# The last expert stage on chosen pairs only: 39 slots of 256 gathered rows in place of eight experts for every row

### What does this kernel compute?

```python
x = x + _L1_ffn_ref(_layernorm(x), router_w, gate_w, gate_b, up_w, up_b, down_w, down_b)
# with xf the 4096 normalised rows, D_MODEL, D_FF, N_EXPERTS, TOP_K = 128, 256, 8, 2
probs = softmax(xf @ router_w.T)
topv, topi = top_k(probs, 2)
probs = probs * mask_of(topi);  probs = probs / (probs.sum(-1, keepdims=True) + 1e-09)
g = einsum('nd,edf->nef', xf, gate_w) + gate_b
u = einsum('nd,edf->nef', xf, up_w) + up_b
expert_out = einsum('nef,efd->ned', silu(g) * u, down_w) + down_b
y = einsum('ne,ned->nd', probs, expert_out)
```

### What does the change do?

The last stage computes only the chosen pairs of row and expert. A table `xs` in HBM has a span of 4096 rows for each expert; it is filled with blank rows early, from the SP queue, and the weights of each expert are packed there into one block (`wpack`). For each group, VectorE writes every normalised row twice (once for each choice, with a code and a weight), picks the two experts with small linked operations, gets ranks by products with a triangular matrix, and GpSimd scatters the rows by indirect DMAs of 128 rows. VectorE then makes two tables: the expert and the first row of each of 39 slots. A slot loads the packed block and a run of 256 rows, computes one expert in plain float32, and scatters its weighted results by two indirect DMAs into `ys`, which is read back in two halves, added to `x_sb` and stored in four parts.

```diff
+SH = 2
+ST = SH * P
+SLOTS = 2 * SPAN // ST + E - 1
+NB = 6
+ROW = C + 2
+BLANK = 2 * G
+ROWS = E * SPAN + E * ST
+LOADS = 2
 ...
 @block.sync
+            filled = xs.rearrange("(p n) c -> p (n c)", p=P)
+            for i in range(ROWS // P // BLANK):
+                sp.dma_start(filled[:, i * BLANK * ROW:(i + 1) * BLANK * ROW], blank[:, :]).then_inc(f_filled, 16)
 ...
-            with sp.Fori(0, GROUPS) as g:
-                sp.wait_ge(f_acc, (E + 1) * (g + 1))
-                sp.dma_start(out[:, bass.ds(g * G, G), :],
-                             xt(g * G, G).rearrange("p (t c) -> p t c", c=C)).then_inc(stored, 16)
+            def slot_weights(at, b):
+                e = sp.value_load(tab_e[0:1, bass.ds(at, 1)], min_val=0, max_val=E - 1)
+                sp.dma_start(wrow[b], wpack[bass.ds(e * P, P), :]).then_inc(s_in[b], 16)
+            def slot_rows(at, b):
+                row = sp.value_load(tab_row[0:1, bass.ds(at, 1)], min_val=0, max_val=ROWS - ST)
+                sp.dma_start(xr[b][:, :, :], xs[bass.ds(row, ST), :].rearrange("(p j) c -> p j c", p=P)).then_inc(s_in[b], 16)
+            def sp_slot(t, c):
+                sp.wait_ge(s_y, NB * t + c + 1)
+                slot_rows(NB * t + c + NB, c)
+                slot_weights(NB * t + c + NB, c)
 ...
+            for i in range(OUTS):
+                for k, dst in enumerate((y1_sb, y2_sb)):
+                    sp.dma_start(dst[:, i * OT * C:(i + 1) * OT * C].rearrange("p (t c) -> p t c", c=C),
+                                 results[:, k, i * OT:(i + 1) * OT, :]).then_inc(o_in[i], 16)
 ...
 @block.gpsimd
+            for c in range(GROUPS):
+                b = c % 3
+                pool.wait_ge(f_dest, c + 1)
+                for j in range(2 * G):
+                    nc.gpsimd.indirect_dma_start(
+                        xs, bass.IndirectOffsetOnAxis(ap=xs_row[b][:, j:j + 1], axis=0),
+                        rowbuf[b][:, j * ROW:(j + 1) * ROW], None).then_inc(f_xs[b], 16)
+            def pool_slot(u):
+                b = u % NB
+                pool.wait_ge(s_y, u + 1)
+                for j in range(SH):
+                    nc.gpsimd.indirect_dma_start(
+                        ys, bass.IndirectOffsetOnAxis(ap=ys_row[b][:, j:j + 1], axis=0),
+                        ysl[b][:, j, :], None, bounds_check=2 * SPAN - 1, oob_is_err=False).then_inc(s_out[b], 16)
 ...
 @block.vector
+            rows_of(0)
+            for c in range(GROUPS):
+                chosen_pair(c)
+                if c + 1 < GROUPS:
+                    rows_of(c + 1)
+                addressed(c)
 ...
 @block.tensor
-                for i in range(2):
-                    chunk = slice((i * E * FC + k) * P, (i * E * FC + k + 1) * P)
-                    mm(bank[k % 2][i][:, :], w_hi[:, chunk], hi, start=True, stop=False)
-                    mm(bank[k % 2][i][:, :], w_hi[:, chunk], lo, start=False, stop=False)
-                    ins = mm(bank[k % 2][i][:, :], w_lo[:, chunk], hi, start=False, stop=True)
+            def slot_turned(u):
+                pe.wait_ge(s_in[u % NB], 16 * LOADS * (u // NB + 1))
+                if u >= 2:
+                    pe.wait_ge(s_xT, u - 1)
+                for j in range(SH):
+                    ins = nc.tensor.transpose(T_ps[u % 2][:, j * P:(j + 1) * P], xr[u % NB][:, j, 0:C], ident_ap)
+                ins.then_inc(s_turned, 1)
+            def slot_gate_up(u):
+                pe.wait_ge(s_xT, u + 1)
+                for f in range(FC):
+                    if u >= 2:
+                        pe.wait_ge(s_h, FC * (u - 2) + f + 1)
+                    for i in range(2):
+                        ins = mm(gu_ps(u, f)[:, i, :], wgu[u % NB][:, i, f, :], xTs[u % 2][:, :], start=True, stop=True)
+                    ins.then_inc(s_gu, 1)
+            def slot_down(u):
+                if u >= 2:
+                    pe.wait_ge(s_y, u - 1)
+                pe.wait_ge(s_h, FC * (u + 1))
+                for j in range(SH):
+                    for f in range(FC):
+                        ins = mm(bank[1][u % 2][:, j * C:(j + 1) * C], hs[u % 2][:, f, j * P:(j + 1) * P], wdn[u % NB][:, f, :],
+                                 start=(f == 0), stop=(f == FC - 1))
+                ins.then_inc(s_down, 1)
```

More of the change, by code:

```diff
@@ L11 @@
 U8 = mybir.dt.uint8
+U32 = mybir.dt.uint32
+I32 = mybir.dt.int32
 AX_X = mybir.AxisListType.X
@@ L35 @@
 FC = 2
+SPAN = TILES * P
+SH = 2
[5 more added lines that the diff above has]
+ROWS = E * SPAN + E * ST
+SKIP = 1e6
+OUTS = 4
+LOADS = 2
+GU, DN, BG, BD = 0, 2 * FC * P, 3 * FC * P, 3 * FC * P + 2 * FC
+WROW = BD + C
 CHUNKS = 4
@@ L70, in perceiver_kernel @@
         wide = [quad[:, 2 * s:2 * s + 2, :] for s in range(2)]
[L75 to L81, removed]
+        ctx_sb = sb("ctx_sb", [P, B * CC])
+        feat_T = sb("feat_T", [P, TILES * P])
         x_sb = sb("x_sb", [P, TILES * C])
@@ L234, in perceiver_kernel @@
         xg = pairs("xg", [P, 2, S + 1])
[L236 to L244, removed]
+        xs = nc.dram_tensor("xs", (ROWS, ROW), F32, kind="Internal").ap()
@@ new lines, in perceiver_kernel @@
+        ys = nc.dram_tensor("ys", (2 * TILES * P, C), F32, kind="Internal").ap()
+        rowbuf = [sb(f"rowbuf{i}", [P, G * 2 * ROW]) for i in range(3)]
+        blank = rowbuf[0]
+        rb = [r[:, :].rearrange("p (j k c) -> p j k c", j=G, k=2) for r in rowbuf]
+        codes = sb("codes", [P, TILES, 2])
+        upper = sb("upper", [P, P])
+        ones_sq = sb("ones_sq", [P, P])
+        base = sb("base", [P, E])
+        carry = sb("carry", [P, E])
+        over = sb("over", [P, E, SPAN // ST])
@@ new lines, in perceiver_kernel @@
+        slot_no = sb("slot_no", [P, SLOTS, E])
+        lower = sb("lower", [P, E, E])
+        r_l, r_s, r_e, r_t, r_2, r_m, r_d = [sb(f"r_{n}", [P, G, E]) for n in ("l", "s", "e", "t", "2", "m", "d")]
+        r_oh, r_p = [sb(f"r_{n}", [P, G, 2, E]) for n in ("oh", "p")]
+        r_k, r_dest = [sb(f"r_{n}", [P, G, 2]) for n in ("k", "dest")]
+        r_top, r_at, r_z, r_z2, r_rc = [sb(f"r_{n}", [P, G]) for n in ("top", "at", "z", "z2", "rc")]
+        xs_row = [sb(f"xs_row{i}", [P, G * 2], U32) for i in range(3)]
@@ new lines, in perceiver_kernel @@
+        t_n, t_tiles, t_cum = [sb(f"t_{n}", [P, E]) for n in ("n", "tiles", "cum")]
+        t_over, t_low, t_le = sb("t_over", [P, E, SPAN // ST]), sb("t_low", [P, E, E]), sb("t_le", [P, SLOTS, E])
+        t_e, t_mc, t_at = [sb(f"t_{n}", [P, SLOTS]) for n in ("e", "mc", "at")]
+        tab_e, tab_row = sb("tab_e", [P, SLOTS], I32), sb("tab_row", [P, SLOTS], I32)
+        xr = [sb(f"xr{i}", [P, SH, ROW]) for i in range(NB)]
+        wpack = nc.dram_tensor("wpack", (E * P, WROW), F32, kind="Internal").ap()
@@ new lines, in perceiver_kernel @@
+        wrow = [ctx_sb[:, i * WROW:(i + 1) * WROW] for i in range(NB)]
+        wgu = [w[:, GU:DN].rearrange("p (i f q) -> p i f q", i=2, f=FC) for w in wrow]
+        wdn = [w[:, DN:BG].rearrange("p (f c) -> p f c", f=FC) for w in wrow]
+        bgu = [w[:, BG:BD].rearrange("p (i f) -> p i f", i=2) for w in wrow]
+        bdn = [w[:, BD:WROW] for w in wrow]
+        ysl = [sb(f"ysl{i}", [P, SH, C]) for i in range(NB)]
+        ys_row = [sb(f"ys_row{i}", [P, SH], U32) for i in range(NB)]
+        xTs = [sb(f"xTs{i}", [P, ST]) for i in range(2)]
@@ L247, in perceiver_kernel @@
+        sgs = [bigf[0][:, i * FC * ST:(i + 1) * FC * ST].rearrange("p (f q) -> p f q", f=FC) for i in range(2)]
+        hs = [bigf[1][:, i * FC * ST:(i + 1) * FC * ST].rearrange("p (f q) -> p f q", f=FC) for i in range(2)]
+        y1_sb, y2_sb = feat_T, ctx_sb
         a_raw, a_vals = sem("a_raw"), sem("a_vals")
@@ L386, in _ @@
                 sp.dma_start(dst, src).then_inc(loaded_later, 16)
+            sp.wait_ge(f_blank, 2)
+            filled = xs.rearrange("(p n) c -> p (n c)", p=P)
+            for i in range(ROWS // P // BLANK):
+                sp.dma_start(filled[:, i * BLANK * ROW:(i + 1) * BLANK * ROW], blank[:, :]).then_inc(f_filled, 16)
+            packed = wpack.rearrange("(e p) w -> p e w", p=P)
+            for e in range(E):
+                chunk = slice(e * FC, (e + 1) * FC)
+                for lo, src in ((GU, w_gate6), (GU + FC * P, w_up6), (DN, w_down6)):
+                    sp.dma_start(packed[:, e, lo:lo + FC * P].rearrange("p (f q) -> p f q", f=FC),
+                                 src[:, chunk, :]).then_inc(f_packed, 16)
+                for lo, at in ((BG, GATE_B), (BG + FC, UP_B)):
+                    sp.dma_start(packed[:, e, lo:lo + FC], cols[:, at + e * FC:at + (e + 1) * FC]).then_inc(f_packed, 16)
+                sp.dma_start(packed[:, e, BD:WROW], b_down6[e:e + 1, :].to_broadcast([P, C])).then_inc(f_packed, 16)
             for s in range(2):
@@ new lines, in slot_weights @@
+            def slot_weights(at, b):
[4 more added lines that the diff above has]
+                sp.dma_start(xr[b][:, :, :], xs[bass.ds(row, ST), :].rearrange("(p j) c -> p j c", p=P)).then_inc(s_in[b], 16)
```

(287 more changed lines are left out.)

90 lines of the change are left out of this document (19 added, 71 removed).

### What did one profiled run look like?

One profiled execution on the slowest core, in us unless ns is written; L12 is line 12 of the kernel. 1 busy time (PEld: TensorE's weight loads), 2 busy tenths in 40 slices (PEclk: granted clock), 3 DMA queues, 4 the chain that ended last, 5 costly groups with the idle time before them and its releaser, 6 DMA issues.

```text
span 1218.8 us, 41426 instructions
## 1 busy us (share of the span) xinstructions
PE 1101.1 (90%) x16741; PEld 929.1 (76%) x16741; DVE 803.8 (66%) x1909; ACT 509.5 (42%) x1275; POOL 349.9 (29%) x490
## 2 busy tenths in 40 slices
PE   2699999787799789999999999999779999999998
PEld 1477777565466678888888899998668888888887
DVE  6779998588534378888886666665555555555555
ACT  1366665343323145544545455554323333333332
POOL 3656667331001333333344344444000000000000
PEclk9699998697699899999999999998659999999999
DMA  9000000000000000000000000000000000000000
GB/s 343 3 2 0 0 0 1 1 1 2 0 1 0 4 16 13 13 16 13 13 16 4 2 0 0 0 0 3 2 0 1 9 9 9 0 9 9 9 9 9
DMA packets 9364, 16.41 MB, mean 13 GB/s; under 512 B 2074, under 2 KB 6606, under 8 KB 8920
## 3 DMA queue, kind: packets, MB, share of 16 engines
q1 hardware_dynamic: 9304, 15.56, 3.7%
HBM read 13.46 MB, written 2.10 MB: 13 GB/s over the span
## 4 chain that ended last, share of the span: by engine, by line
PE 63%; issue 15%; DVE 13%; POOL 6%; ACT 1%; POOLq 1%; DMA 0%; DVEq 0%; SPq 0%; ACTq 0%
PE quad L1430 9%; PE bank L1320 6%; PE bank L1421 5%; PE bank L1335 5%; PE bank L1423 5%; PE bank L1422 5%; PE quad L1276 3%; PE quad L1300 3%; PE quad L1179 2%; PE bank L1268 2%; DVE big L811 2%; POOL rstd L411 1%; PE bank L1151 1%; PE quad L1182 1%; PE bank L1377 1%
## 5 line engine op out<-in xcount | busy, mean ns | idle before, releaser
L1058 DVE SCALAR_TENSOR_TENSOR probsT<-bank,cols_sb,probsT 128x512 f32<-128x512 f32 x128 | 96.2, 751 | 140.9 <-ACT probsT L695 140.9
L981 DVE TENSOR_REDUCE sm<-quad 128x8 f32<-128x1024 f32 (+1 forms) x128 | 117.2, 958 | 104.3 <-PE quad L1300 104.2
L695 ACT ACTIVATE probsT<-bank,cols_sb 128x512 f32<-128x512 f32 x128 | 88.0, 687 | 199.5 <-PE bank L1423 199.5
L625 ACT ACTIVATE probsT<-bank 128x512 f32<-128x512 f32 (+1 forms) x256 | 154.2, 603 | 21.2 <-PE bank L1335 21.0
L1335 PE MATMUL bank<-id_sb,big 128*128 128x128 f32 (+1 forms) x1024 | 157.5, 278 | 0.0
L1430 PEld LDWEIGHTS quad<-wdown,probsT 128*128 128x128 f32 x1024 | 134.2, 191 | 11.4 <-DVE probsT L1058 0.9
L515 POOL TENSOR_TENSOR qm<-xT,hm 128x512 f32<-128x512 f32 x64 | 66.5, 1040 | 250.0 <-ACT xT L645 135.5
L1430 PE MATMUL quad<-wdown,probsT 128*128 128x128 f32 x1024 | 135.0, 275 | 0.7 <-DVE probsT L1058 0.7
L1335 PEld LDWEIGHTS bank<-id_sb,big 128*128 128x128 f32 (+1 forms) x1024 | 122.1, 143 | 0.5 <-issue 0.3
L973 DVE TENSOR_TENSOR big<-quad,sm 128x1024 f32<-128x1024 f32 (+1 forms) x128 | 116.5, 952 | 0.0
L1421 PE MATMUL bank<-feat_hi,w_hi 128*128 (+1 forms) x256 | 113.1, 442 | 0.3 <-DVE rl_all L1018 0.3
(11 more groups left out here) (227 smaller groups left out, 2125.8 us busy)
## 6 DMA issues: line engine op xcount, KB each, us to landing
ctx_sb<-in_ctx SPq DMA_DIRECT2D x4, 768.0 KB, 8.0
ctxT_s<-in_ctxT SPq DMA_DIRECT2D x32, 96.0 KB, 1.9
x_sb<-in_x SPq DMA_DIRECT2D x4, 512.0 KB, 6.6
out<-x_sb SPq DMA_DIRECT2D x8, 256.0 KB, 2.0
wgu<-in_w_gate SPq DMA_DIRECT2D x1, 1024.0 KB
wgu<-in_w_up SPq DMA_DIRECT2D x1, 1024.0 KB
wdown<-in_w_down SPq DMA_DIRECT2D x1, 1024.0 KB
wqkv<-in_w_qkv SPq DMA_DIRECT2D x3, 192.0 KB
```

The source lines that it names most:

```text
L625: nc.scalar.activation(pT[(c - 1) % 2][0:keys, r * 512:(r + 1) * 512], T_ps[r % 2][0:keys, :], EXP).then_inc(d_pTs, 1)
L695: nc.scalar.activation(sg[k % 2], bank[k % 2][0][:, :], ACT.Silu, bias=col(GATE_B + k)).then_inc(f_silu, 1)
L981: v.tensor_reduce(top, scores, AX_X, MAX).then_inc(d_nmx, 1)
L1058: v.scalar_tensor_tensor(hf[k % 2], bank[k % 2][1][:, :], col(UP_B + k), sg[k % 2], ADD, MUL).then_inc(f_h, 1)
```

### How long did it take before?

| what | value |
|---|---|
| time, median of 3 | 1216.06 us |
| profiled execution: its time, its span | 1220.82 us, 1218.8 us |
| busy share PE, PEld, DVE, ACT, POOL | 90%, 76%, 66%, 42%, 29% |
| span by stretch: 900 to 1219 us, PE busy, granted clock | 307.45 of 319 us, 0.98 |
| span by stretch: 880 to 900 us, PE busy, granted clock | 19.17 of 20 us, 0.50 |
| gate and up products (L1421), first and last start | 896.8 us, 1211.4 us |
| chain that ended last: share of PE | 63% |
| DMA, first of 40 slices; later slices of the last stage | 343 GB/s; 9 GB/s |

### Did it help?

The kernel now needs 7.8% less time.

The changed kernel takes 1121.88 us, the median of four runs (1120.72 to 1126.11), against 1215.38 us before: ratio 0.9225, 95% interval 0.9201 to 0.9248, 93.5 us less. The profiled execution is the longest of the four, 1126.11 us, with a span of 1124.0 us.

The account below looks back on a forecast made before the run. The last stage was taken as bound by TensorE; routing 86, tables and first loads 10, slots 137 and end 22 make 255 us in place of 346, about 1128. Predicted 1130 us, 8 times in 10 within 1075 to 1225.

Parts of the forecast that it names:

- Slots: Last stage, expert products: 39 slots at 3.5 us each, 137 us; 119 us at full clock without hand-overs.
- half a microsecond of hand-overs: In each slot: hand-overs between four engines raise TensorE's 3.0 us to 3.5 us.
- Routing: Longer routing pass of the last stage: 10.7 us a group, 86 us for eight groups.
- The model of a group: One routing group: 27 linked VectorE operations 5.4 us, eight normalisations 2.2, waits on rank products 3; 10.7 us.
- Tables and first loads: Last stage, besides routing and slots: tables and the first loads may take 10 us.
- The rival of slow indirect DMAs: GpSimd's 142 indirect DMAs bound routing and slots: at 2.6 us each, kernel 1271 us; slower by over 0.5% has 0.14.
- break-even: Time per GpSimd indirect DMA, in routing and slots, at which the change gains nothing: near 2.2 us.
- harmlessness up to 1.3 us: GpSimd's indirect DMAs in routing and slots hide behind the other terms up to 1.3 us each.
- the end: After the slots: 4.2 MB of results return and 2.1 MB leave, some 18 us, 22 with last addition and store.
- The early fill of 18 MB: Early fill, before the last stage: runs beside stages that hardly use DMA; no time added in the sum.

### Why was the prediction right, and where its terms were not?

**The main cause.** The stage was bound by TensorE computing eight experts for every row where two are used. With the expert loop cut to two and nothing gathered, the kernel before fell from 1219 to 1008 us, the stage from 346 to 137 us. The change gets as few products but pays some 120 us for choosing: its stage takes 258 us. The stage before less the stage after, 88 us, and 6.5 us won ahead of the stage make the two profiled spans' 94.8 us.

**Where the 120 us go.** Up to a slot's first transposes the stage takes 116 us; in the two-expert kernel the first gate product comes after 24. The results come back through HBM, which ends 25 us behind the last weighted result. The slots themselves, 117 us, cost about what the two-expert loop did (113 us, from 892.9 us to its end), though they hold 9984 rows and plain float32 products.

**Slots: forecast 3.5 us each and 137 us, measured 117.** The forecast had TensorE's 3.0 us nearly right (2.84 in the chain of waits; the two transposes take 0.22 us together, where it had 0.22 each) and added half a microsecond of hand-overs that did not appear: with two slots in flight TensorE was busy for all of most 10 us stretches, at a granted clock of 1.00. Taking its up products away shortened a slot from 2.86 to 2.56 us only, so the margin to the next bound is a tenth; halving the scatters as well left 2.56. TensorE's waits then end on the loads of weight blocks; whether SP's issuing of them, their transfer or the loop from a slot's result to the load for the slot six later binds was not separated.

**Routing: forecast 86 us for eight groups, measured 93.** The model of a group, 5.4 us of linked operations, 2.2 of normalisations and 3 of waits for rank products, held: 10.7 us forecast, 10.95 measured from one group's addresses to the next, of which VectorE waits 2.9 us for rank products and 0.7 for logits, and normalises for 2.1. Missing were the first group's 16.5 us, which nothing overlaps, and 4 us ahead of it in which the statistics of the last tiles are finished.

**Tables and first loads: forecast 10 us, measured 19.** This term was undersized by nearly half. VectorE has the last addresses at 963.4 us and the tables some 4 us later. GpSimd is then still issuing, until 975.2 us; the last scatter lands at 979.5, and only then are rows loaded. That scatter took 5.3 us to land, where the median of the routing's scatters is 2.3: the six weight loads, issued as soon as the tables stood, kept the DMA engines 98% busy from 971 to 978 us. With half of the scatters left out none took over 2.8 us; that the weight loads delay them was not tested by itself. The forecast had weighed the scatters as a pace, not as a queue to be emptied at the end. With half of them left out the gap fell from 19.0 to 16.4 us and no further, as SP's work then stood in front: after 4.3 us for the tables it took 7.0 us to issue six weight loads, and the first rows 5.0 us more. So the queue explains 2.6 of the 9 us that were missing, and SP's serial issuing, which the forecast did not price, most of the rest.

**The rival of slow indirect DMAs.** The forecast saw break-even near 2.2 us each and harmlessness up to 1.3 us. They took 0.96 to 0.98 us and began 1.26 to 1.28 us apart, at the edge of harmless. The Trainium skill, page "DMA: Bandwidth & Descriptors", section "Latency and other measured facts", gives about 1 us for the first byte of a DMA whose descriptors GpSimd writes, and calls it emission overhead; the trace's 0.96 us per issue is near that. The shortest time from issue to landing was 2.1 us.

**What the forecast had not named.** The old weight split on GpSimd slowed VectorE in the second stage: four normalisations took 6.38 us beside it, against 0.28 each without. With such copies put back into the changed kernel four normalisations took 5.53 us, and the stretch that holds them 45 us in place of 39; the kernel's time, 1126.6 us, has an interval that overlaps that of the changed one, so the size rests on the traces. Between the two profiled executions that stretch gave 4.9 of the 6.5 us won ahead of the last stage. The rest is within what the runs scatter: the four runs without the copies entered it at 860.7 to 866.2 us, the one with them put back at 868.8. The Trainium skill, page "SBUF — State Buffer", section "Who interferes with whom", says that VectorE in some modes and GpSimd take one pair of ports in turn, and that the later one waits for the whole instruction; the trace agrees as far as it goes: the longest normalisation took 4.66 us before and 4.68 with the copies put back, beside subtractions of 4.5 us, and 0.79 in the changed kernel.

That the total came so close is luck, as errors cancelled: slots 20 us under; routing 7, first loads 9 and the end 3 over (25 us in place of 22, in the first 3.3 of which GpSimd still issues scatters), 4 for statistics, and 6.5 us won ahead of the stage. The early fill of 18 MB cost nothing that can be seen: from the second stage's last query product to the third stage's first up product, while it runs, it is 44.3 us after and 46.0 before.

### What carries over to other kernels?

A choice of two in eight does not buy three quarters of the stage: routing, scatters and the trip through HBM took 120 of the 209 us that the products gave up, and where the dense stage runs at full clock and the routing at half (granted clocks of 0.98 and 0.50 here), this price is best counted by itself before the gather is built. Price the end of a queue as well as its pace: a producer that keeps up in the steady state still has its last group to issue and land. And look at what a removed preparation step was slowing down elsewhere.

### What was not expected of the hardware?

VectorE's 128 x 128 normalisation, 0.28 us in the chain, took 1.4 to 1.6 us on average beside GpSimd's 128 x 2048 casts and subtractions (1.9 and 4.5 us each). TensorE's granted clock stood at 0.50, the lower of its two levels (1.2 and 2.4 GHz), through the routing pass, where TensorE was busy 30.5 of 60 us (890 to 950), and at 1.00 from 1000 to 1100 us, where it was busy 97.2 of 100 us. Loading a table entry and issuing one load took SP 1.1 us and more, and without up products its steps for two loads followed each other every 2.4 to 2.7 us, close to the slot's 2.84.
